# Scores prepared between projection blocks, softmax sums taken from a node's last edge, and GpSimd's gather loop written out, in a graph attention and expert kernel

## The chip, the core and the metric

The kernel runs on one core of one Trainium2 chip. The metric is the device time of one execution in microseconds (us). TensorE, VectorE, ScalarE, GpSimd and SyncE appear in the profile as PE (PEld for its weight loads), DVE, ACT, POOL and SP; "SPq" marks an instruction of SyncE's queue that issues a transfer.

## The reference

```
N, E, H, C = 3125 nodes, 50000 edges sorted by dst, 4 heads, 256 channels
xp    = layernorm(x) @ W                      # 3125 x 1024
a_src = sum_c xp * att_src ; a_dst likewise   # one score per node and head
edges += self loops (node n to node n)
e     = leaky_relu(a_src[src] + a_dst[dst], 0.2)
m     = segment_max(e, dst) ; ee = exp(e - m[dst]) ; z = segment_sum(ee, dst)
x1    = x + relu(segment_sum(xp[src] * ee / z[dst], dst) + bias)
out   = x1 + experts(layernorm(x1))           # 8 experts, 781 tokens each, 1024 -> 512 -> 1024
```

## The kernel before

Everything is in stages that end in a barrier: each `nc.Block()` starts on every engine when the one before is over on all. 128 partitions (P) hold either 128 nodes of one of 25 node blocks (NB) or 392 edges each (EC).

- **setup** makes constants: `iota` (0 to 3199 in each partition), `ident`, `pcol`.
- **stage_order** loads the edges, checks that they are sorted (a sort in an If that is not taken follows), and loads W as a high and a low part.
- **stage_nodes** loops over the 25 blocks. TensorE does `transposes(b+1)` and then `project(b)`; VectorE does `normalise(b)`, then `out(b-2)` (bias and the eight score sums, which go to `atab`), then some work on the sorted edges that a small table of block numbers assigns (`ROWS_AT`, `BEFORES`, `STARTS_AT`, `CNT_AT`, `PATHS`, `ENDS_AT`): where each node's edges start (`start`, `start_i`), and the list of 220 items. SyncE loads x four blocks ahead (`load(b)`), stores blocks of xp (`store(b)`) and, at block `STARTS_AT + 2`, writes `start` to memory, waits for it and reads it back shifted.
- **stage_scores** gives each edge its source's score. At its start VectorE fills `zeros`, splits the source index in a low part (`src_lo`, transposed on TensorE, written as `low_t` and read back broadcast as `spread`, in seven pieces) and a high part, makes three bf16 parts of the score table and the one-hot `high`. The loop then has 98 steps of four columns: `low_hot` (DVE), `pick` (12 matmuls, then a product with `high` on DVE), and `total` (a reduce over the 25 blocks). GpSimd scatters `atab` to each node's first edge in `laid_scores`; after the loop VectorE fills these eight values along the node's edges (`edge_d`: scans, a carry over partitions through TensorE, a combination).
- **stage_weights** takes the segment maximum with two scans and carries (`carried`), the exponentials for the edge and for the node itself, splits both in three bf16 parts (`PARTS`), and writes one record of 20 numbers per edge (`rec_all` to `edge_records`).
- **stage_messages** has 220 items of 256 edges, each with one node block. Per item: SyncE loads the records; VectorE computes row numbers (`index`, L1004 and L1007), the one-hot of the destination (`weigh`, L987, whose `iota` slice depends on a register loaded with `value_load`), and adds the item's sums to `big` (L996) and `acc_side` (L998); GpSimd gathers 2 x 128 rows of xp, after a small instruction, `gate`, that carries the waits (its loop has registers); ScalarE makes eight weighted one-hots (L973); TensorE multiplies 16 times for the messages (L1033) and twice for the side sums (L1036: sum of weights, the node's own weight, a count). Rows and records have eight buffers, the sums two, the one-hots four.
- **stage_residual**, **stage_select** and **stage_experts** are not touched but for the start of the first, which builds `rz` and `wself` from `acc_side`.

`own.link(x)` waits for x at once; `own.add(x)` does not.

## Time and profile before

| what | value |
|---|---|
| median of 3 runs | 2392.12 us (2391.74 to 2392.78) |
| profiled execution | 2391.39 us, its span 2389.6 us |
| PE, DVE, ACT, POOL busy | 85%, 61%, 36%, 30% of the span |
| mean granted TensorE clock | 0.873 of full speed |
| stages, us from the span's start | order to 31, nodes to 342, scores to 531, weights to 598, messages to 1407, residual to 1561, select to 1706, experts to the end |

A row of a timeline reads: start, duration, engine, line, instruction, output and inputs by name, count, and in brackets the idle time before it and what ended it. Buffers cut out of `big` appear under that name in the early stages. A row of a group gives count, busy time, mean duration in ns, and the idle time of the engine before the group's instructions with its releaser. A duration overlaps the start of the next one by up to 0.1 us on VectorE, so starts are compared where a sum matters.

### The profile page before, as it was taken

How to read it: one execution, taken by the hardware profiler on the slowest of the kernel's cores; microseconds unless marked ns; L12 is line 12 of the kernel's file. 1: busy time of each engine (PE TensorE's matmuls, PEld its weight loads, DVE VectorE, ACT ScalarE, POOL GpSimd, SP SyncE). 2: the span in 40 equal slices, each digit the busy share in tenths (PEclk: the TensorE clock that was granted, in tenths of full speed). 3: DMA queues.
4: the chain of work that ended last, by engine and by line, in shares of the span. 5: the costliest groups of instructions: out<-in, count | busy, mean ns of one | idle time of the engine just before them, and what ended most of it. 6: DMA issues, size and time to landing. Idle time of an engine off the chain costs nothing. (4 is left out here: it accounts for less than half of the span.)

```text
span 2389.6 us, 38676 instructions
## 1 busy us (share of the span) xinstructions
PE 2022.7 (85%) x10755; PEld 1744.6 (73%) x10755; DVE 1463.0 (61%) x3236; ACT 858.3 (36%) x2237; POOL 706.6 (30%) x895
## 2 busy tenths in 40 slices
PE   3999967740799999999999969921599999999997
PEld 3888856630688888888888859920488888888885
DVE  5777869998455555555555569678633443343341
ACT  2111100013566666666666657600122222222220
POOL 0400014000666666666666610000112222322222
PEclk9999985555899999999999975555599999999999
DMA  4422323201788888888888759550335544655443
GB/s 182 166 95 63 101 106 113 88 0 67 272 267 262 263 264 263 268 274 261 264 262 263 265 185 320 201 216 0 124 118 149 124 125 125 159 108 139 111 85 54
DMA packets 156669, 404.83 MB, mean 169 GB/s; under 512 B 58004, under 2 KB 58900, under 8 KB 155200
## 3 DMA queue, kind: packets, MB, share of 16 engines
q0 software_dynamic: 80096, 261.17, 36.4%
q1 hardware_dynamic: 76080, 141.33, 16.9%
q10 hardware_dynamic: 432, 1.57, 0.2%
q8 instruction: 32, 0.52, 0.1%
q14 instruction: 29, 0.24, 0.0%
HBM read 359.13 MB, written 70.74 MB: 180 GB/s over the span
## 5 line engine op out<-in xcount | busy, mean ns | idle before, releaser
L1033 PE MATMUL msg<-rows,hot 128*128 128x256 f32 x3520 | 791.8, 385 | 62.8 <-DMA rows<-xp_rows,rows_i 62.8
L1033 PEld LDWEIGHTS msg<-rows,hot 128*128 128x128 f32 x3520 | 652.3, 190 | 142.9 <-issue 62.9
L973 ACT ACTIVATE hot<-one,rec 128x128 f32<-128x128 bf16 x1760 | 537.7, 388 | 285.9 <-DVE one L987 285.9
L960 POOL DMA_INDIRECT rows<-xp_rows,rows_i x440 | 438.7, 997 | 185.1 <-issue 182.7
L996 DVE TENSOR_TENSOR big<-big,msg 128x1024 f32 x220 | 268.7, 1221 | 155.7 <-PE side L1036 150.2
L102 POOL TENSOR_TENSOR gate<-gate 1x1 f32<-1x1 f32 x284 | 52.0, 183 | 579.7 <-DVE e_out L1601 364.3
L987 DVE TENSOR_SCALAR one<-iota,rec 128x128 bf16 x440 | 110.9, 294 | 165.2 <-issue 163.9
L1601 DVE TENSOR_SCALAR e_out<-e_op,e_pr 128x1024 f32<-128x1024 f32 (+1 forms) x56 | 71.8, 1282 | 196.5 <-PE e_op L1662 192.6
L756 PE MATMUL pick_ps<-table,low_hot 128*128 128x100 bf16 x1176 | 115.4, 284 | 48.6 <-DVE low_hot L682 48.6
L756 PEld LDWEIGHTS pick_ps<-table,low_hot 128*128 128x128 bf16 x1176 | 94.4, 140 | 69.9 <-issue 45.3
L1626 ACT CAST e_x_high<-e_tp 128x512 fp32r<-128x512 f32 (+1 forms) x112 | 55.4, 535 | 220.7 <-PE e_tp L1654 220.7
L1662 PE MATMUL e_op<-w_high,e_hidden_high 128*128 128x512 f32 (+1 forms) x448 | 126.5, 404 | 7.6 <-DVE e_hidden_low L1585 7.6
L1583 DVE CAST e_hidden_high<-e_hidden 128x392 fp32r<-128x392 f32 x64 | 23.4, 366 | 174.8 <-ACT e_hidden L1635 174.8
L1618 ACT CAST w_high<-w_raw 128x2048 fp32r<-128x2048 f32 x32 | 60.4, 1914 | 191.7 <-DMA w_raw<-in_L_ffn_w 154.2
L1662 PE MATMUL e_op<-w_high,e_hidden_low 128*128 128x512 f32 (+1 forms) x448 | 122.3, 394 | 0.0
L1662 PE MATMUL e_op<-w_low,e_hidden_high 128*128 128x512 f32 (+1 forms) x448 | 122.0, 394 | 0.0
L1635 ACT ACTIVATE e_hidden<-e_hp 128x392 f32<-128x392 f32 x64 | 31.8, 498 | 217.8 <-PE e_hp L1662 217.8
L1543 POOL DMA_INDIRECT out_rows<-e_out,e_idx x56 | 98.7, 1762 | 31.9 <-issue 25.4
L1662 PE MATMUL e_hp<-e_x_high,w_high 128*128 128x390 f32 (+1 forms) x512 | 103.5, 344 | 0.5 <-DVE e_x_low L1574 0.5
L653 POOL DMA_INDIRECT laid_scores<-atab,start_i x25 | 32.4, 1297 | 241.0 <-DMA laid_scores<-big 233.7
L1662 PE MATMUL e_hp<-e_x_low,w_high 128*128 128x390 f32 (+1 forms) x512 | 102.3, 342 | 0.0
L562 PE MATMUL pp<-w_high,x_high 128*128 128x512 f32 x400 | 102.0, 397 | 0.0
(286 smaller groups left out, 2997.2 us busy)
## 6 DMA issues: line engine op xcount, KB each, us to landing
w_raw<-in_L_ffn_w SPq DMA_DIRECT2D x32, 1024.0 KB, 6.1
xp_rows<-big SPq DMA_DIRECT2D x25, 512.0 KB, 2.9
r_xn<-xp_rows SPq DMA_DIRECT2D x25, 512.0 KB, 6.0
spread<-low_addresses SPq DMA_DIRECT2D x7, 1792.0 KB, 6.5
big<-in_x SPq DMA_DIRECT2D x24, 512.0 KB, 5.6
r_x<-in_x SPq DMA_DIRECT2D x24, 512.0 KB, 4.9
xn_rows<-r_xn SPq DMA_DIRECT2D x24, 512.0 KB, 3.8
out_rows<-big SPq DMA_DIRECT2D x1, 12288.0 KB
```

The source lines that it names most:

```text
L562: t = nc.tensor.matmul(pp[i][:, c:c + 512], s[i][:, k * P:(k + 1) * P], w[:, k, c:c + 512], start=(m == 0 and k == 0), stop=(m == len(pass ...
L756: m = nc.tensor.matmul(pick_ps[i][:, c, :], hot[i][:, c, :], part[k][:].rearrange("p b h -> p (b h)"), start=(k == 0), stop=(k == 2))
L960: nc.gpsimd.indirect_dma_start(got[q][:, k, :], None, g.xp[:, :], bass.IndirectOffsetOnAxis(rows_i[q][:, k:k + 1], 0), bounds_check=NP - 1 ...
L973: ins = nc.scalar.activation(hot[q % HB][:, k, h, :], one[q % HB][:, k, :], ACT.Copy, scale=rec[q][:, k, h:h + 1])
L987: nc.vector.tensor_scalar(one[q % HB][:, k, :], nodes, rec[q][:, k, DST_AT:DST_AT + 1], None, ALU.is_equal).then_inc(one_done, 1)
L996: nc.vector.tensor_tensor(at, at, msg[q % 2][:], ALU.add).then_inc(added, 1)
L1033: nc.tensor.matmul(msg[q % 2][:, h * C:(h + 1) * C], hot[q % HB][:, k, h, :], got[q][:, k, h * C:(h + 1) * C], start=(k == 0), stop=(k == ...
L1543: nc.gpsimd.indirect_dma_start(out[:, :], bass.IndirectOffsetOnAxis(idx[i][0:size(t), t:t + 1], 0), ob[t % 2][0:size(t), :], None, bounds_ ...
L1601: v.tensor_scalar(ob[j][0:size(t), :], op[j][0:size(t), :], pr[i][0:size(t), t:t + 1], None, ALU.mult).then_inc(o_scaled, 1)
L1618: nc.scalar.copy(piece_of(w1h if j < 2 else w2h, j), raw[j % 2][:]).then_inc(wh_done, 1)
L1626: nc.scalar.copy(xh[:, k:k + 4, t * P:t * P + wide(t)], tp[u % 2][:, :, 0:wide(t)]).then_inc(xh_done, 1)
L1662: m = nc.tensor.matmul(dst, left(a, k), right(b, k), start=(n == 0 and k == 0), stop=(n == len(passes) - 1 and k == tiles - 1))
```

## The change

Side sums go: a message item has 16 matmuls, one accumulation, and records of 8 numbers. The maximum `most` and the running sum of weights `total` are kept per edge in a new array `mz`; GpSimd fetches a node's pair from its last edge (`end_i`) with 25 extra gathers (`NODES_AT`) among the message items. A node's own weight is computed per node (`own_e`, `wself`). GpSimd's message loop is written out over constants, without `gate`. The one-hot is made from the fixed first 128 numbers of `iota` and a base per item. `iota` shrinks to 256 columns. From stage_scores to the node loop move: the fill of `laid_scores` (now by ScalarE, four transfers), the split of the source index, `low_t`, the first piece of `spread`, the one-hot `high` (now bf16, in quarters) and the marks of segment ends. The score table and `picked` are laid out head first, so that `total` reads neighbouring numbers. The fill along a node's edges (`filled`) has four values instead of eight, and is used a second time, in stage_weights, for the sum. The diff, cut to its core:

```diff
-REC = 20
-W_AT, DST_AT, SRC_AT, SUMMED_AT, BLOCK_AT = 0, 4, 5, 6, 19
+REC = 8
+W_AT, DST_AT, SRC_AT, BLOCK_AT = 0, 4, 5, 6
...
+    g.iota = sb("iota", [P, IOTA])
...
+        BEFORES = {8 + n: (4 * n, 4 * n + 4) for n in range(6)}
+        STARTS_AT, CNT_AT, LOW_AT, ITEMS_AT = 14, 15, 17, 20
+        PATHS = {16: 0, 17: PATH, 18: 2 * PATH, 19: 3 * PATH}
+        HIGHS = {20: 0, 21: QC, 22: 2 * QC, 23: 3 * QC}
...
+                        sp.wait_ge(zero_done, 2)
+                        for n in range(4):
+                            sp.dma_start(g.laid.rearrange("(p n) r -> p (n r)", p=P)[:, n * ZERO:(n + 1) * ZERO], zeros).then_inc(zero_out, 16)
+                    if b == LOW_AT + 2:
+                        sp.wait_ge(lt_copied, 1)
+                        sp.dma_start(g.low.rearrange("(t c) p -> c t p", t=4), low_t[0:QC, :, :]).then_inc(low_out, 16)
+                    if b == LOW_AT + 4:
+                        sp.wait_ge(low_out, 16)
+                        sp.dma_start(g.spread0.rearrange("p n e -> p (n e)"), g.low[0:PIECE, :].rearrange("c p -> (c p)").unsqueeze(0)
+                                     .broadcast_to([P, PIECE * P])).then_inc(spread_in, 16)
...
+                def marks():
+                    own.add(v.tensor_scalar(g.same[:], g.nf[:], -1.0, 1.0, ALU.mult, ALU.add))
+                    own.add(v.tensor_tensor_scan(g.seen_f[:], g.nf[:], g.nf[:], 0.0, ALU.max, ALU.max))
+                    own.link(v.tensor_tensor_scan(g.seen_l[:, ::-1], g.nl[:, ::-1], g.nl[:, ::-1], 0.0, ALU.max, ALU.max))
+
+                def marked():
+                    own.add(v.tensor_tensor_scan(g.unseen[:], g.same[:], g.same[:], 1.0, ALU.mult, ALU.min))
+                    for t in (g.seen_f, g.seen_l, g.nf, g.nl):
+                        own.add(v.tensor_scalar(t[:], t[:], NEG, None, ALU.mult))
+                    own.wait()
...
+                    own.add(v.tensor_tensor(before[:], start[:], after[:], ALU.is_equal))
+                    own.link(v.tensor_scalar(after[:], after[:], -1.0, None, ALU.add))
+                    for t in (start, after):
+                        own.add(v.scalar_tensor_tensor(out=t[:], in0=before[:], scalar=float(BEYOND), in1=t[:], op0=ALU.mult,
+                                                       op1=ALU.add))
+                    own.wait()
+                    own.add(v.tensor_copy(g.start_i[:], start[:]))
+                    own.link(v.tensor_copy(g.end_i[:], after[:]))
+
+                def sources():
+                    own.link(v.tensor_scalar(part_i, g.src_i[:], P - 1, None, ALU.bitwise_and))
+                    v.tensor_copy(src_lo, part_i).then_inc(src_lo_done, 1)
+                    dve.wait_ge(src_lo_done, 1)
+                    own.link(v.tensor_scalar(part_i, g.src_i[:], P.bit_length() - 1, None, ALU.logical_shift_right))
+                    own.link(v.tensor_copy(src_hi, part_i))
+
+                def highs(a):
+                    v.tensor_tensor(g.high[:, a:a + QC, :], src_hi[:, a:a + QC].unsqueeze(2).broadcast_to([P, QC, NB]),
+                                    g.iota[:, 0:NB].unsqueeze(1).broadcast_to([P, QC, NB]), ALU.is_equal).then_inc(high_done_, 1)
...
+                    if b == 5:
+                        marks()
+                    if b == 6:
+                        marked()
                     if b in BEFORES:
...
                     if b == CNT_AT:
                         steps_at()
+                        sources()
                     if b in PATHS:
                         path(PATHS[b])
-                    if b == ENDS_AT:
+                    if b == LOW_AT:
+                        dve.wait_ge(lt_done, 1)
+                        v.tensor_copy(low_t[0:QC, :, :], lps[0:QC, :, :]).then_inc(lt_copied, 1)
+                    if b == ITEMS_AT:
+                        items()
+                    if b in HIGHS:
+                        highs(HIGHS[b])
+                    if b == ITEMS_AT + 1:
                         ends()
...
+                    if b == STARTS_AT:
+                        act.wait_ge(lines_read, NB + 1)
+                        cells = zeros.rearrange("p (n r) -> p n r", r=2 * H)
+                        for at, value in ((0, NEG), (H, 0.0)):
+                            nc.scalar.activation(cells[:, :, at:at + H], g.iota[:, 0:H].unsqueeze(1).broadcast_to([P, ZERO // (2 * H), H]),
+                                                 ACT.Copy, bias=value, scale=0.0).then_inc(zero_done, 1)
...
+def filled(v, dve, own, out, inp, same, unseen, ends, ends_in, ends_done, row2, tps, shifted, run, run_in, carry_done, carry, cps):
+
+
+
+
+    for r in range(H):
+        own.add(v.tensor_tensor_scan(out[:, :, r], same[:], inp[:, :, r], 0.0, ALU.mult, ALU.add))
+    own.wait()
+    own.add(v.tensor_copy(ends[:, 0, :], out[:, EC - 1, :]))
+    own.link(v.tensor_copy(ends[:, 1, :], unseen[:, EC - 1:EC].broadcast_to([P, H])))
+    v.engine_nop().then_inc(ends_in, 1)
+    dve.wait_ge(ends_done, 1)
+    own.link(v.tensor_copy(row2[:], tps[:]))
+    own.add(v.memset(shifted[:], 0.0))
+    own.link(v.tensor_tensor_scan(run[:], row2[:, 1, :], row2[:, 0, :], 0.0, ALU.mult, ALU.add))
+    own.link(v.tensor_copy(shifted[:, 1:P], run[:, 0:P - 1]))
+    v.engine_nop().then_inc(run_in, 1)
+    dve.wait_ge(carry_done, 1)
+    own.link(v.tensor_copy(carry[:], cps[:]))
+    for r in range(H):
+        own.add(v.scalar_tensor_tensor(out=out[:, :, r], in0=unseen[:], scalar=carry[:, r:r + 1],
+                                       in1=out[:, :, r], op0=ALU.mult, op1=ALU.add))
+    own.wait()
...
+        spread = [g.spread0] + [sb(f"spread{i}", [P, PIECE, P], BF16)[:] for i in range(1, 3)]
+        part = [sb(f"table{i}", [P, H, NB], BF16) for i in range(3)]
...
+        picked = [sb(f"picked{i}", [P, BATCH, H, NB]) for i in range(2)]
...
+                for r in range(1, RING):
...
-                pool.wait_ge(zero_out, 16)
...
-                own.link(v.tensor_scalar(part_i[:], g.src_i[:], P - 1, None, ALU.bitwise_and))
-                v.tensor_copy(src_lo[:], part_i[:]).then_inc(src_lo_done, 1)
...
-                own.link(v.tensor_tensor(high, src_hi[:].unsqueeze(2).broadcast_to([P, EC, NB]),
-                                         g.iota[:, 0:NB].unsqueeze(1).broadcast_to([P, EC, NB]), ALU.is_equal))
...
+                    v.tensor_tensor(picked[i][:], pick_ps[i][:].rearrange("p n (h b) -> p n h b", h=H),
+                                    high[:, bass.ds(s * BATCH, BATCH), :].unsqueeze(2).broadcast_to([P, BATCH, H, NB]),
...
-                                    picked[i].rearrange("p n b h -> p n h b"), AX.X, ALU.add).then_inc(edge_s_done, 1)
+                                    picked[i][:], AX.X, ALU.add).then_inc(edge_s_done, 1)
...
-                for r in range(2 * H):
-                    own.add(v.tensor_tensor_scan(g.edge_d[:, :, r], same[:], g.edge_d[:, :, r], 0.0, ALU.mult, ALU.add))
...
+                filled(v, dve, own, g.edge_d[:, :, H:2 * H], g.edge_d[:, :, H:2 * H], same, unseen, ends, ends_in, ends_done, row2, tps, shifted,
+                       run, run_in, carry_done, carry, cps)
...
-                carried(0, fmax, a_s, nf, seen_f, EC - 1, False)
+                own.add(v.tensor_scalar(block_of[:], cur, 1.0, None, ALU.mult))
+                own.link(v.tensor_tensor(bmax[:], a_s, d_s, ALU.max))
+                v.tensor_scalar(block_of[:], block_of[:], P.bit_length() - 1, None, ALU.logical_shift_right).then_inc(blocks_done, 1)
+                carried(0, fmax, bmax, nf, seen_f, EC - 1, False)
...
+                own.add(v.tensor_tensor(most, bmax[:], d_d, ALU.add))
+                own.link(v.tensor_tensor(ew[:], a_s, d_d, ALU.add))
+                for t in (most, ew[:]):
+                    own.add(v.scalar_tensor_tensor(out=t, in0=t, scalar=SLOPE, in1=t, op0=ALU.mult, op1=ALU.max))
...
+                own.link(v.tensor_tensor(ew[:], ew[:], most, ALU.subtract))
                 v.engine_nop().then_inc(e_in, 1)
...
-                for a, b in rec_halves:
-                    for n in range(PARTS):
-                        parts = [summed[:, a:b, at + n * H:at + (n + 1) * H] for at in (0, SELF_AT)]
-                        for t, part in zip((ew, sw), parts):
-                            own.add(v.tensor_copy(part, t[:, a:b, :]))
-                        own.wait()
-                        if n < PARTS - 1:
-                            for t, part in zip((ew, sw), parts):
-                                own.add(v.tensor_tensor(t[:, a:b, :], t[:, a:b, :], part, ALU.subtract))
-                            own.wait()
-                    v.engine_nop().then_inc(rec_done, 1)
...
+                own.link(v.tensor_tensor(g.own_e[:], g.atab[:, :, 0:H], g.atab[:, :, H:2 * H], ALU.add))
+                own.link(v.scalar_tensor_tensor(out=g.own_e[:], in0=g.own_e[:], scalar=SLOPE, in1=g.own_e[:], op0=ALU.mult, op1=ALU.max))
+                own.add(v.memset(g.node_mz[:, :, H:2 * H], 0.0))
+                own.add(v.tensor_copy(g.node_mz[:, :, 0:H], g.own_e[:]))
+                dve.wait_ge(e_done, 1)
+                filled(v, dve, own, total, rec[:, :, W_AT:W_AT + H], g.same, g.unseen, ends, ends_in, ends_done, row2, sum_tps, sum_shifted,
+                       sum_run, run_in, carry_done, sum_carry, sum_cps)
+                v.engine_nop().then_inc(mz_done, 1)
...
+                nc.scalar.copy(rec[:, :, DST_AT:DST_AT + 1], cur.unsqueeze(2)).then_inc(fixed, 1)
+                nc.scalar.copy(rec[:, :, SRC_AT:SRC_AT + 1].bitcast(I32), g.src_i[:].unsqueeze(2)).then_inc(fixed, 1)
+                act.wait_ge(blocks_done, 1)
+                nc.scalar.copy(rec[:, :, BLOCK_AT:BLOCK_AT + 1], block_of[:].unsqueeze(2)).then_inc(fixed, 1)
+                nc.scalar.activation(rec[:, :, REC - 1:REC], cur.unsqueeze(2), ACT.Copy, scale=0.0).then_inc(fixed, 1)
+                nc.scalar.activation(g.big[:], g.iota[:, 0:1].unsqueeze(2).broadcast_to([P, NB, D]), ACT.Copy, scale=0.0).then_inc(zeroed, 1)
+                act.wait_ge(zeroed, 1)
...
-                for n, (a, b) in enumerate(rec_halves):
-                    sp.wait_ge(rec_done, n + 1)
-                    sp.dma_start(g.rec.rearrange("(p n) r -> p n r", p=P)[:, a:b, :], rec[:, a:b, :]).then_inc(rec_out, 16)
...
+                sp.wait_ge(fixed, 4)
+                sp.wait_ge(e_done, 1)
+                sp.dma_start(g.rec.rearrange("(p n) r -> p n r", p=P), rec[:]).then_inc(rec_out, 16)
+                sp.wait_ge(mz_done, 1)
+                sp.dma_start(g.mz.rearrange("(p n) r -> p n r", p=P), mz[:]).then_inc(mz_out, 16)
+                sp.wait_ge(rec_out, 16)
+                sp.wait_ge(mz_out, 16)
...
-                nc.gpsimd.memset(g.gate[0:1, 1:2], 0.0).then_inc(gated, 1)
...
-                def gather(i, t, q, first):
-                    if not first:
+                for i in range(ITEMS):
+                    q = i % GB
+                    if i >= GB:
                         pool.wait_ge(sums_done, i - GB + 1)
                     pool.wait_ge(index_done, i + 1)
-                    gate(nc, g, gated, i)
                     for k in range(SUB):
                         nc.gpsimd.indirect_dma_start(
                             got[q][:, k, :], None, g.xp[:, :], bass.IndirectOffsetOnAxis(rows_i[q][:, k:k + 1], 0),
                             bounds_check=NP - 1, oob_is_err=False).then_inc(got_in[q], 16)
-                each(pool, gather)
+                    if i in NODES_AT:
+                        b = NODES_AT[i]
+                        nc.gpsimd.indirect_dma_start(
+                            g.node_mz[:, b, :], None, g.mz[:, :], bass.IndirectOffsetOnAxis(g.end_i[:, b:b + 1], 0),
+                            bounds_check=NC * CH - 1, oob_is_err=False).then_inc(node_in, 16)
+                pool.wait_ge(node_in, 16 * NB)
 
...
-                    b = dve.value_load(g.blk_i[0:1, bass.ds(i, 1)], min_val=0, max_val=NB - 1)
-                    nodes = g.iota[:, bass.ds(b * P, P)]
                     dve.wait_ge(rec_in[q], 16 * (t + 1))
...
-                        nc.vector.tensor_scalar(one[q % HB][:, k, :], nodes, rec[q][:, k, DST_AT:DST_AT + 1], None,
-                                                ALU.is_equal).then_inc(one_done, 1)
+                        nc.vector.tensor_scalar(one[q % HB][:, k, :], g.iota[:, 0:P], base_f[:, bass.ds(i, 1)],
+                                                rec[q][:, k, DST_AT:DST_AT + 1], ALU.add, ALU.is_equal).then_inc(one_done, 1)
 
...
                     nc.vector.tensor_tensor(at, at, msg[q % 2][:], ALU.add).then_inc(added, 1)
-                    at = g.acc_side[:, bass.ds(b, 1), :].rearrange("p a n -> p (a n)")
-                    nc.vector.tensor_tensor(at, at, side[q % 2][:], ALU.add).then_inc(added, 1)
...
+                nc.vector.tensor_scalar(base_f[:], blk_f[:], float(P), None, ALU.mult).then_inc(blk_done, 1)
...
-                            nc.tensor.matmul(msg[q % 2][:, h * C:(h + 1) * C], hot[q % HB][:, k, h, :],
-                                             got[q][:, k, h * C:(h + 1) * C], start=(k == 0), stop=(k == SUB - 1))
-                    for k in range(SUB):
-                        t_ = nc.tensor.matmul(side[q % 2][:], one[q % HB][:, k, :],
-                                              rec[q][:, k, SUMMED_AT:SUMMED_AT + SUMMED // 2].bitcast(BF16),
-                                              start=(k == 0), stop=(k == SUB - 1))
-                    t_.then_inc(sums_done, 1)
+                            ins = nc.tensor.matmul(msg[q % 2][:, h * C:(h + 1) * C], hot[q % HB][:, k, h, :],
+                                                   got[q][:, k, h * C:(h + 1) * C], start=(k == 0), stop=(k == SUB - 1))
+                    ins.then_inc(sums_done, 1)
...
+                own.link(v.tensor_tensor(wself[:], g.own_e[:], g.node_mz[:, :, 0:H], ALU.subtract))
+                v.engine_nop().then_inc(own_in, 1)
+                dve.wait_ge(own_done, 1)
+                own.link(v.tensor_tensor(rz[:], g.node_mz[:, :, H:2 * H], wself[:], ALU.add))
...
+                act.wait_ge(own_in, 1)
+                nc.scalar.activation(wself[:], wself[:], ACT.Exp).then_inc(own_done, 1)
```

## Rows read from the trace of the kernel before

**Rows 1.** The message stage in a stretch: busy time of each engine, clock, DMA.

```profile
900.00:1000.00 100.00, 100.00 (x503) 85.93 (x502) 58.79 (x169) 67.93 (x224) 60.44 (x84) 1.00 0.82 266
```

**Rows 2.** Groups by line in the message stage, 620 to 1400 us.

```profile
L1033 PE MATMUL msg<-rows,hot 128*128 128x256 f32 x3477 | 780.5, 384 | 0.0
...
L960 POOL DMA_INDIRECT rows<-xp_rows,rows_i x430 | 428.5, 996 | 182.8 <-issue 181.2 <-PE side L1036 0.3 <-POOL gate L102 0.2
L996 DVE TENSOR_TENSOR big<-big,msg 128x1024 f32 x218 | 266.2, 1221 | 151.1 <-PE side L1036 145.6 <-issue 5.5
```

**Rows 3.** Timeline of one message item: TensorE's weight loads.

```profile
1103.37 0.31 PEld L1036 LDWEIGHTS side<-rec,one 128*128 128x128 bf16 x2
...
1103.62 3.32 PEld L1033 LDWEIGHTS msg<-rows,hot 128*128 128x128 f32 x16
```

**Rows 4.** Groups by line of the whole span: score loop, a path, a strided instruction.

```profile
L756 PE MATMUL pick_ps<-table,low_hot 128*128 128x100 bf16 x1176 | 115.4, 284 | 48.6 <-DVE low_hot L682 48.6
...
L695 DVE TENSOR_REDUCE edge_s<-big 128x400 f32 (+1 forms) x98 | 83.8, 856 | 0.0
...
L477 DVE TENSOR_TENSOR big<-step_at,iota 128x1320 f32<-128x1320 f32 x4 | 6.1, 1531 | 0.0
...
L831 DVE SCALAR_TENSOR_TENSOR fmax<-seen_f,carry,fmax 128x392 f32<-128x392 f32 x4 | 3.5, 950 | 0.0
```

**Rows 5.** Timeline of the start of stage_scores.

```profile
342.62 2.67 DVE L661 MEMSET big<- 128x3136 f32 x1 [2.21 <-PEq L89]
...
347.77 0.25 DVE L671 CAST table<-atab 128x100 bf16<-128x100 f32 x1
...
349.02 10.36 DVE L676 TENSOR_TENSOR big<-src_hi,iota 128x9800 f32<-128x9800 f32 x1
...
359.41 0.62 DVE L682 TENSOR_SCALAR low_hot<-spread,pcol 128x512 bf16<-128x512 bf16 x2
```

**Rows 6.** Timeline of the end of the score loop and of its stage.

```profile
513.26 0.35 DVE L721 TENSOR_SCALAR same<-first 128x392 f32<-128x392 f32 x1
...
531.64 0.36 DVE L801 TENSOR_SCALAR nf<-first 128x392 f32<-128x392 f32 x1 [0.52 <-PEq L631]
```

**Rows 7.** Timeline of stage_weights.

```profile
534.73 3.58 DVE L814 TENSOR_TENSOR_SCAN fmax<-nf,edge_s 128x392 f32<-128x392 f32 x4
...
544.64 3.58 DVE L814 TENSOR_TENSOR_SCAN bmax<-nl,fmax 128x392 f32<-128x392 f32 x4
...
570.92 1.14 DVE L852 CAST rec_all<-first 128x392 bf16<-128x392 f32 x1
...
572.31 1.51 ACT L879 ACTIVATE rec_all<-fmax 128x1568 f32<-128x1568 f32 x1
...
591.44 0.56 DVE L864 CAST rec_all<-sw 128x784 bf16<-128x784 f32 x1
...
598.66 0.28 DVE L1016 CAST item_block<-blk_i 128x220 f32<-128x220 int32 x1 [6.66 <-PEq L795]
```

**Rows 8.** Timeline of node blocks with `rows` between them.

```profile
53.43 1.02 PEld L549 LDWEIGHTS tp<-ident,big 128*128 128x128 f32 x8
...
65.20 1.02 PEld L549 LDWEIGHTS tp<-ident,big 128*128 128x128 f32 x8
...
69.52 1.89 DVE L447 TENSOR_TENSOR big<-big,node 128x1664 f32<-128x1664 f32 x1
...
77.52 0.86 PEld L549 LDWEIGHTS tp<-ident,big 128*128 128x128 f32 x8 [0.59 <-DVE big L412]
```

**Rows 9.** Timeline of SyncE's wait at block 18.

```profile
224.01 0.37 SPq L369 DMA_DIRECT2D edge_starts<-start  x1
...
239.04 0.38 SPq L372 DMA_DIRECT2D after<-edge_starts  x1
```

**Rows 10.** Timeline of setup.

```profile
1.09 2.79 POOL L116 IOTA iota_int<- 128x3200 int32 x1 [0.65 <-PEq L113]
...
4.01 1.83 DVE L124 CAST iota<-iota_int 128x3200 f32<-128x3200 int32 x1 [3.15 <-POOL pcol_int L117]
```

272 lines of the change are left out of this document (109 added, 163 removed).

## The prediction

> **What bounds the kernel now.** I read the slices of the span first: every stage ends in a barrier, so the time is a sum of stages and each has a bound of its own. Then stretches by stage, groups by line, and timelines where stages begin and end.
>
> The message stage is the longest, and TensorE sets it: in 100 us it is busy for 100.00, at the full clock (2.4 GHz), VectorE for 58.8, GpSimd for 60.4, the DMA engines for 82% [rows 1]. One item is 18 matmuls, so 503 in 100 us are 27.9 items of 3.58 us (3.59 below, over the whole stage). The two weight loads of the side start at 1103.37, the first of the next 16 at 1103.62 [rows 3]: the side costs 0.25 us, and 3.34 is left.
>
> In the score loop VectorE has no gap before its reduce, while TensorE's matmuls wait 48.6 us for VectorE; 98 steps from 359.4 to 513.3 are 1.57 us each [rows 4 to 6]. Ahead of it lie 16.8 us in which nothing but VectorE works for the path [rows 5], behind it 18.3 us of fill [rows 6], then 67.0 us of stage_weights, again VectorE [rows 7]. In the node stage TensorE is the bound and VectorE works beside it, with little room: see below.
>
> **The change part by part.**
>
> *Messages.* 220 items lose the 0.25 us between side and message loads: 55 us. What could be next? VectorE loses L998 (0.09 us from start to start, the rest overlapped) and one `value_load`. Before each L996 it stood idle 151.1/218 = 0.69 us [rows 2]; if none of that were slack, its own period would be 3.59 - 0.09 = 3.50 and the gain 20 us; if all of it is waiting and the load that goes costs nothing, it is 2.81, well under 3.34. I take 55, low end 20. GpSimd: 1.0 us per gather plus 182.8/430 = 0.43 us idle gives at most 2 x 1.42 = 2.84 us per item, with one gather more for every eighth item (0.18 us apiece), still under 3.34 [rows 2]. DMA: 82% at 3.59 becomes 88% at 3.34, with rows of 0.96 MB per item unchanged. The row buffers are eight deep, so a late gather has items of cover; if that cover were gone each lateness would be TensorE's. `gate` goes from an engine that waits anyway: nothing. The high end is 58 us (the 3.32 of the 16 loads alone per item [rows 3]).
>
> *Score loop.* `total` reduces 400 numbers in 856 ns, read 16 bytes apart. In the carry (L831), 392 numbers 16 bytes apart take 950 ns: 2.4 ns each. In a path (L477) 1320 results that lie side by side take 1531, and the 9800 of `high` 10360: 1.04 each and 157 fixed [rows 4, 5]. A reduce of 400 neighbours then takes 416 + 157 = 573, 283 less. VectorE's step falls from 1.57 to 1.29 us. But the 12 matmuls take 115.4 us / 98 = 1.18 us and start only behind `low_hot`, with a semaphore's delay; I add 0.03 for this, an estimate. I take 0.265 x 98 = 26 us. Ends: 0 if the layout isn't what costs, 0.31 x 98 = 30.
>
> The Trainium skill (page SBUF — State Buffer, the note on cachelines under Door 1) says that SBUF is read in lines of 16 bytes and that a step to a new line each time costs; the trace agrees with it by the pair of L831 and L477. Its page VectorE: DVE Perf Modes (the perf-mode tier table, and the formula of N + 151 cycles) has a reduce at one number per cycle whatever its layout, 574 ns for 400; by that alone nothing would be won here, but then 856 is unexplained.
>
> *Start of stage_scores.* From 342.6 to 359.4 VectorE clears `zeros`, splits indices, makes the table (347.77 to 349.02, 1.25 us) and `high` (10.36) [rows 5]. Only the table stays, read at wider steps: 1.6 us. 16.8 - 1.6 = 15.2 us. The second piece of `spread` is needed 14 steps (18 us) later, which hides its load.
>
> *Fill.* From 513.3 to 531.6 are 18.3 us [rows 6]; one pass with four values is what `carried` takes, 544.64 - 534.73 = 9.9 [rows 7], plus the 0.5 us barrier. Gain 8.0.
>
> *stage_weights.* Before: 531.6 to 598.7, 67.0 us. After: two `carried`, 19.8. Between 534.73 + 19.8 and 570.9 lie nine full-width instructions and two short ones in 16.4 us: 1.75 and 0.3. After has six and two: 11.1, so the exponential starts at 30.9 (was 39.3). Table load and exponential: 573.8 - 570.9 = 2.9. Then `filled` 9.9, which the single transfer of records hides under, and the transfer of `mz`: the last one of before took from 592.0 to 598.66, 6.7. Sum 50.4: gain 16.5. ScalarE's copies and its 21.5 us clear of `big` end about 25 us in, ahead of 30.9: hidden, with 5 us to spare. Ends: 13 (transfer of 10) to 18.
>
> *Node stage, the price.* How much may VectorE do between blocks? With the two instructions of `rows` (69.52 to 73.36, 3.84 us) TensorE's next transposes began at 77.52, not at 65.20 + 11.77 = 76.97, 11.77 being the block before [rows 8]. So 3.84 costs 0.55 and 3.29 nothing; directly behind a block that was late, another 0.48 is free. The moved work, block by block, in prices of like instructions (a scan 3.58/4 = 0.90 us [rows 7], 392 plain numbers at most 0.57, by the same rule, a small one 0.2): marks 2.1 and 2.1 us; four `befores` 2.7; split of indices with `steps_at` 2.6; a path 2 x 1.53 = 3.1 [rows 4]; path with `low_t` 3.8; items and a quarter of `high` 0.9 + 10.36/4 + 0.1 = 3.6; quarter and `ends` 3.8; quarters 2.7. Only three pass 3.29. The first meets TensorE while it does the four moved transposes (half of the 1.02 that eight take [rows 8], its own price), the second costs 0.3, the third 0.03. Together 0.9 us.
>
> SyncE's queue has a stall of its own: `start` is written at 224.0 and the wait ends at 239.0 [rows 9], 15 us in which no load of x goes out. Behind it now stand four more issues (1.7 us) and 1.6 MB, some 6 us at 266 GB/s, before x of the next block, which VectorE needs about two blocks and a path (23.5 + 3.1) after 223.9, at 250.5. 239.4 + 1.7 + 6 + about 2 to 5 is 249 to 252. I take 1 us, ends 0 and 5. ScalarE's two fills (1 us) fit in its idle time.
>
> *Setup.* Counting 3200 columns takes 2.79 us, converting them 1.83, both with all others waiting [rows 10]. With 256 columns I take 0.35 and 0.3: 4.0 us.
>
> *Start of stage_residual.* Seven small instructions become four and an exponential, and all end before the first rows of xp arrive: nothing. What the last item gives at its end is under 0.2 us.
>
> Sum: 55 + 26 + 15.2 + 8.0 + 16.5 + 4.0 - 0.9 - 1 = 122.8 us. The profiled execution took 2391.4 (span 2389.6 and 1.8 around it), so 2268.6; the runs' median is 0.7 above it: 2269 us.
>
> **The rivals.**
>
> *The reduce is no faster* (what costs is its 16 small outputs, or four short dimensions): all but the 26 us, 2295. For it: this reduce has a shape of its own. Against it: the other strided rows. 12%.
>
> *VectorE takes over in the message stage*: items at 3.50, 35 us less gain, 2304. For it: 0.69 us idle is not much, and early in the stage its gaps are "issue". Against it: one `value_load` goes with L998. 6%.
>
> *Slower: GpSimd's written-out loop starves TensorE.* All 440 gathers now come with waits of their own and 25 more between them. If each took twice its 1.0 us, an item would be 2 x (2.0 + 0.43) = 4.9 us, 220 x 1.27 = 279 us over today's, less the 68 won elsewhere: 2603. It decides from (3.59 + 68/220) = 3.90 us per item on. Nothing in the rows but the novelty speaks for it. 3%.
>
> *The change doesn't do what it says*: sides go but something of the moved work comes back, as a stall in the node stage of 10 us and more, by x arriving late: about 2282. 7%, inside the range below.
>
> **How the numbers follow.** 0.2%, 4.8 us, is about what a measurement of this kernel can tell from no change. The forecast with its own range, 2254 to 2284, has 70%; the reduce 12%, VectorE 6%, late x 7%, slower 3%, no net change for a reason not seen 2%. Low end: 58 and 30 instead of 55 and 26, 18 instead of 16.5, and a first gather that starts a few us sooner: 2254, rounded to 2253. The high end takes in the reduce's case: 2297. Both hold about 85% in the cases and a little less for what I have mis-sized. Faster 0.95, same 0.02, slower 0.03.
>
> **What would show it.** Messages: 3.34 us from item to item with TensorE at 100%; any idle time before L1033's successor names the new bound. Score loop: reduce at 0.57 us and steps of 1.30. stage_scores begins with its first `low_hot` 1.6 us after the barrier. stage_weights 50 us. Node blocks at 11.77 us, one of 12.3 and one of 12.1, and VectorE waiting for x at the third block after `starts` or not. The prediction is wrong if the message items stay above 3.4, or if the clock in the message stage isn't full.

## The result, and the profile after

The changed kernel takes 2298.96 us (median of 4 runs, 2296.76 to 2301.02), the kernel before beside it 2392.03: a ratio of 0.961, interval 0.9594 to 0.9627. It is 93 us faster, not 123, and lies 2 us above the top of my range. The profiled execution took 2301.0 us (span 2299.2), 90.4 less than that of before. Since stages end in barriers, the difference can be split without a rest. A stage lasts here from its first instruction, issued transfers included, to that of the next; entries are rounded to 0.1:

| stage (us) | before | after | gain forecast | gain measured |
|---|---|---|---|---|
| setup and order (end) | 31.2 | 29.1 | 4.0 | 2.1 |
| nodes | 311.4 | 312.5 | -1.9 | -1.1 |
| scores | 189.0 | 144.8 | 49.2 | 44.2 |
| weights | 67.0 | 49.4 | 16.5 | 17.6 |
| messages | 808.5 | 775.2 | 55 | 33.3 |
| residual, select | 298.9 | 298.5 | 0 | 0.4 |
| experts | 683.5 | 689.7 | 0 | -6.2 |
| sum | | | 122.8 | 90.4 |

Three rows hold the missing 32 us: messages 22, experts 6, scores 5. First the message stage as a stretch (busy time of PE, its weight loads, VectorE, ScalarE, GpSimd; clock, DMA share, GB/s), which answers to [rows 1]:

```profile
900.00:1000.00 100.00, 100.00 (x465) 87.96 (x464) 63.88 (x146) 70.94 (x232) 60.50 (x62) 1.00 0.82 270
```

TensorE is busy throughout at the full clock, as forecast, but 465 matmuls in 100 us are 29.1 items of 16, so 3.44 us each and not 3.34. The groups by line from 650 to 1280 us (busy, mean ns, idle before and what ended it), as [rows 2]:

```profile
L1088 PE MATMUL msg<-rows,hot 128*128 128x256 f32 x2921 | 630.6, 379 | 0.0
L1088 PEld LDWEIGHTS msg<-rows,hot 128*128 128x128 f32 x2920 | 554.7, 190 | 75.5
...
L1012 POOL DMA_INDIRECT rows<-xp_rows,rows_i x366 | 362.0, 989 | 241.3 <-DVE rows_i L1060 106.1 <-issue 93.5 <-PE msg L1088 41.7
L1051 DVE TENSOR_TENSOR big<-big,msg 128x1024 f32 x183 | 223.5, 1221 | 182.3 <-PE msg L1088 178.4 <-issue 3.9
L1042 DVE TENSOR_SCALAR one<-iota,item_base,rec 128x128 bf16<-128x128 f32 x364 | 110.9, 355 | 4.2
```

630.6 us for 2921 matmuls are 215.9 ns each, 16 of them 3.45 us. VectorE still waits 1.0 us per item for TensorE (178.4/183), so nothing has taken TensorE's place; it is TensorE's own pace that was taken for shorter than it is. A timeline of 8 us shows no break at the item's border:

```profile
999.73 8.58 PE L1088 MATMUL msg<-rows,hot 128*128 128x256 f32 x39
```

The score loop, groups by line, as [rows 4]:

```profile
L811 PE MATMUL pick_ps<-table,low_hot 128*128 128x100 bf16 x1173 | 96.6, 255 | 42.0 <-DVE low_hot L758 41.3
...
L765 DVE TENSOR_TENSOR picked<-pick_ps,big 128x400 f32<-128x400 f32 x97 | 55.5, 572 | 7.1 <-PE pick_ps L811 5.4
L771 DVE TENSOR_REDUCE edge_s<-picked 128x400 f32 (+1 forms) x96 | 53.6, 559 | 0.0
```

The reduce is at 559 ns (573 forecast, 856 before). But VectorE now waits for TensorE as well as TensorE for VectorE. VectorE's timeline at the start, the end of the loop and the end of the stage, as [rows 5, 6]:

```profile
341.60 0.25 DVE L749 CAST table<-atab 128x100 bf16<-128x100 f32 x1 [1.88 <-PEq L87]
...
342.92 0.83 DVE L758 TENSOR_SCALAR low_hot<-big,pcol 128x512 bf16<-128x512 bf16 x2
...
476.10 3.56 DVE L673 TENSOR_TENSOR_SCAN edge_d<-same,edge_d 128x392 f32<-128x392 f32 x4
...
486.40 0.36 DVE L894 TENSOR_SCALAR block_of<-dst_f 128x392 int32<-128x392 f32 x1 [0.52 <-PEq L724]
```

The first comparison comes 1.3 us after the stage's start (16.8 before, 1.6 forecast). The fill lasts 10.3 (18.4 before, 10.4 forecast). The loop between them lasts 133.2 us, 1.36 per step, where 1.30 was forecast. The end of stage_weights, as [rows 7]:

```profile
518.83 1.51 ACT L927 ACTIVATE rec_all<-ew 128x1568 f32<-128x1568 f32 x1
...
530.24 0.32 SPq L949 DMA_DIRECT2D edge_most_and_sum<-most_and_sum  x1
...
535.86 0.28 DVE L1069 CAST item_block<-blk_i 128x220 f32<-128x220 int32 x1 [5.70 <-PEq L863]
```

From the stage's first instruction (486.4) the exponential ends after 33.9 us (33.8 forecast), the last sums after 43.8, and the last transfer takes 5.6. Last the start of the experts, which no row stood for. GpSimd's queue after, then before:

```profile
1609.51 0.09 POOL L1570 MEMSET gate<- 1x1 f32 x1 [319.44 <-POOLq L1338]
1619.43 0.18 POOL L100 TENSOR_TENSOR gate<-gate 1x1 f32<-1x1 f32 x1 [9.83 <-issue]
1619.79 3.08 POOL L1578 DMA_INDIRECT xg<-xn_rows,e_idx  x1 [0.18 <-POOL gate L100]
```

```profile
1707.52 0.18 POOL L102 TENSOR_TENSOR gate<-gate 1x1 f32<-1x1 f32 x1 [1.34 <-DVE e_pr L1561]
1708.20 0.95 POOL L1529 DMA_INDIRECT xg<-xn_rows,e_idx  x1 [0.49 <-issue]
```

`gate` is one addition of one number. Before, it runs 1.34 us after the instruction ahead of it; after, 9.83 us, with nothing in the profile that it waits for, though the stage's code is the same in both. The first token gather starts 10.3 us into the stage instead of 2.1, those behind it come 10 us late, and the experts end 6.2 us later.

### The profile page after: what moved, and what is told of

Read it like the earlier page. It is cut to its first block and busy times, and to the rows that moved or that the text cites. A ratio compares the mean times of both kernels' runs of the same rounds, so it can differ in the third digit from the quotient of the medians.

```text
span 2299.2 us, 35828 instructions
## 1 busy us (share of the span) xinstructions
PE 1975.5 (86%) x10318; PEld 1719.5 (75%) x10318; DVE 1423.3 (62%) x2998; ACT 860.6 (37%) x2242; POOL 680.0 (30%) x699
## 5 line engine op out<-in xcount | busy, mean ns | idle before, releaser
L1088 PE MATMUL msg<-rows,hot 128*128 128x256 f32 x3520 | 761.7, 380 | 21.2 <-ACT hot L1030 21.2
L1088 PEld LDWEIGHTS msg<-rows,hot 128*128 128x128 f32 x3520 | 669.9, 190 | 112.7 <-ACT hot L1030 21.2
L1051 DVE TENSOR_TENSOR big<-big,msg 128x1024 f32 x220 | 268.6, 1221 | 226.1 <-PE msg L1088 221.9
L100 POOL TENSOR_TENSOR gate<-gate 1x1 f32<-1x1 f32 x64 | 11.7, 183 | 462.4 <-DVE e_out L1650 363.8
L1042 DVE TENSOR_SCALAR one<-iota,item_base,rec 128x128 bf16<-128x128 f32 x440 | 134.6, 355 | 4.7
L811 PE MATMUL pick_ps<-table,low_hot 128*128 128x100 bf16 x1176 | 96.8, 255 | 42.0 <-DVE low_hot L758 41.3
L811 PEld LDWEIGHTS pick_ps<-table,low_hot 128*128 128x128 bf16 x1176 | 79.2, 124 | 59.8 <-issue 24.0
L1711 PE MATMUL e_hp<-e_x_high,w_low 128*128 128x390 f32 (+1 forms) x512 | 101.7, 340 | 0.0
```

The lines of the kernel that those rows point to most:

```text
L811: m = nc.tensor.matmul(pick_ps[i][:, c, :], hot[i][:, c, :], part[k][:].rearrange("p h b -> p (h b)"), start=(k == 0), stop=(k == 2))
L1042: nc.vector.tensor_scalar(one[q % HB][:, k, :], g.iota[:, 0:P], base_f[:, bass.ds(i, 1)], rec[q][:, k, DST_AT:DST_AT + 1], ALU.add, ALU.is ...
L1051: nc.vector.tensor_tensor(at, at, msg[q % 2][:], ALU.add).then_inc(added, 1)
L1088: ins = nc.tensor.matmul(msg[q % 2][:, h * C:(h + 1) * C], hot[q % HB][:, k, h, :], got[q][:, k, h * C:(h + 1) * C], start=(k == 0), stop= ...
L1711: m = nc.tensor.matmul(dst, left(a, k), right(b, k), start=(n == 0 and k == 0), stop=(n == len(passes) - 1 and k == tiles - 1))
```

## The experiments

Each kernel is the kernel after with the edit shown (shortened), except e1, which is an edit of the kernel before. The last column is the ratio to the kernel before, measured beside each, as a 95% interval. The stage lengths are as in the table above (the message item is the distance from the second item's first matmul to the last item's, over 218):

| kernel | order | scores | message item | messages | experts | time, us | ratio to before |
|---|---|---|---|---|---|---|---|
| before | 24.5 | 189.0 | 3.591 | 808.5 | 683.5 | 2392.03 | 1 |
| after | 26.4 | 144.8 | 3.453 | 775.2 | 689.7 | 2298.96 | 0.9594 to 0.9627 |
| e1 side out of before | 24.7 | 188.9 | 3.459 | 779.9 | 685.0 | 2363.79 | 0.9861 to 0.9894 |
| e2 224 columns | 25.9 | 143.6 | | 697.3 | 691.4 | 2222.86 | one run |
| e3 early gate | 24.6 | 145.4 | | 775.0 | 683.0 | 2293.01 | 0.9569 to 0.9601 |
| e4 seven buffers | 24.5 | 134.9 | | 776.1 | 689.6 | 2289.84 | 0.9553 to 0.9585 |
| e5 old table order | 26.3 | 165.8 | | 776.0 | 689.6 | 2323.55 | one run |
| e6 two parts | 25.7 | 135.8 | | 775.9 | 689.2 | 2292.71 | one run |
| e7 24 transposes | 24.6 | 144.0 | | 775.8 | 689.1 | 2299.41 | 0.9598 to 0.963 |
| e8 together | 26.4 | 134.9 | | 775.3 | 683.5 | 2285.54 | 0.9533 to 0.9565 |
| e9 after again | 26.3 | 143.1 | 3.459 | 777.3 | 690.1 | 2299.77 | 0.9601 to 0.9627 |
| e10 side put back | 24.4 | 143.2 | 3.590 | 806.3 | 689.1 | 2329.78 | one run |
| e11 46 transposes | 24.4 | 145.5 | 3.453 | 776.3 | 690.2 | 2301.53 | 0.9605 to 0.9635 |
| e12 both | 24.8 | 134.9 | 3.453 | 776.8 | 682.9 | 2284.18 | 0.9534 to 0.956 |

### What the side costs: e1, e10, e2

e1 (the kernel before):

```
                     for k in range(SUB):
-                        t_ = nc.tensor.matmul(side[q % 2][:], one[q % HB][:, k, :], rec[...], ...)
                     t_.then_inc(sums_done, 1)
...
-                    nc.vector.tensor_tensor(at, at, side[q % 2][:], ALU.add).then_inc(added, 1)
```

> The kernel before, with the two side matmuls of each item and the addition of their result left out (the side sums stay zero, so the weights that are divided by are not the reference's). By the prediction the side costs 0.25 us per item: items go from 3.59 to 3.34 us, and the message stage loses 55 us, 808 to about 753. The rival, formed from the trace after: a matmul of 256 columns starts 0.2153 us after the one ahead of it whatever surrounds it, so 16 of them take 3.445 us, the side costs 0.14 to 0.16 us, and the stage loses only 31 to 35 us, to about 775. A third, that the loss is due to the written-out gathers or to the slower comparison with two scalars of the kernel after: then this kernel, which has neither, comes near 3.34.

Measured: 3.459 us per item and 779.9 us, 28.6 less. This kernel leaves the side sums out, and has neither the written-out gathers nor the slower comparison, yet comes to the same item as the kernel after (3.453, and 3.459 in its second profile, e9), so neither of these is the cause. The side costs 0.13 us.

e10 puts two such matmuls into the kernel after:

```
+                    for k in range(SUB):
+                        ins = nc.tensor.matmul(side[q % 2][:], one[q % HB][:, k, :], g.iota[:, 0:13].bitcast(BF16), ...)
                     ins.then_inc(sums_done, 1)
```

> The kernel after, with two small matmuls of 26 columns put back at the end of each message item, on constants and with a result that nobody reads. By the prediction they cost 0.25 us per item and the stage goes from 775 to 830 us; by what the first experiment showed (3.459 without them, 3.591 with them) 0.13 to 0.14 us, 3.59 per item, and a stage of 804 to 806 us. If VectorE's side additions, which do not come back here, were part of the 0.13, it is less.

Measured: 3.590 us and 806.3, 31.1 more than the kernel after. From both sides it is 0.13 to 0.14 us, and all of it is TensorE's. Timeline of e10:

```profile
1002.96 0.31 PEld L1092 LDWEIGHTS side<-iota,one 128*128 128x128 bf16 x2
1003.17 0.20 PE L1092 MATMUL side<-iota,one 128*128 128x26 bf16 x2
1003.20 3.32 PEld L1089 LDWEIGHTS msg<-rows,hot 128*128 128x128 f32 x16
1003.23 3.70 PE L1089 MATMUL msg<-rows,hot 128*128 128x256 f32 x16
...
1006.79 0.30 PEld L1089 LDWEIGHTS msg<-rows,hot 128*128 128x128 f32 x2
```

It is the picture of [rows 3], and the last row is what I hadn't looked at. Two loads of 0.19 us in 0.30 us: the second starts 0.11 us after the first, where the others start 0.216 after the one ahead of them, (3.32 - 0.30)/14. So sixteen loads in 3.32 us hold one short step, right behind the side. It stands there in all 176 items from 650 to 1280 us, of this kernel and of the kernel before alike (108 ns), and without the side it is gone: all but one of the 2918 steps of the kernel after in that stretch are long. Taking the side out gives back the 0.244 us between its first load and the next message load, but the short step grows by 0.216 - 0.108, and 0.137 us is left. The item is 16 x 0.2158, not the side's distance less. Why the step behind the side is short, the traces don't say.

e2 changes the length of the matmuls:

```
-    ins = nc.tensor.matmul(msg[q % 2][:, h * C:(h + 1) * C], hot[...], got[q][:, k, h * C:(h + 1) * C], ...)
+    ins = nc.tensor.matmul(msg[q % 2][:, h * C:h * C + 224], hot[...], got[q][:, k, h * C:h * C + 224], ...)
```

> The kernel after, with 224 instead of 256 columns in each message matmul (32 features of each head are left out of the sums, and of the addition behind them). If the columns set TensorE's pace, start to start goes from 215 to about 188 to 190 ns (7/8, where the weight loads of 190 ns each would begin to count) and the item from 3.45 to 3.0 to 3.05 us, the stage from 775 to about 685 us. If VectorE, GpSimd or the transfers already set the item, it stays at 3.4 and more. If the loads of 190 ns set it, likewise 3.4.

Its groups, 700 to 1200 us:

```profile
L1089 PE MATMUL msg<-rows,hot 128*128 128x224 f32 x2584 | 495.5, 354 | 4.9 <-ACT hot L1031 4.7
L1089 PEld LDWEIGHTS msg<-rows,hot 128*128 128x128 f32 x2583 | 485.9, 190 | 14.1 <-ACT hot L1031 10.9 <-issue 1.9 <-DVE big L1052 0.9
```

500 us for 2584 matmuls are 193.5 ns each, 3.10 per item (3.0 to 3.05 expected), the stage 697.3 (685). The columns set the pace at 256; at 224 the loads are busy for 97% and seem to be next (4.9 of the 500 us are waits for ScalarE and others). So neither GpSimd nor the transfers would have stood in the way down to 3.1 us, and VectorE hardly: its addition is shorter here too, 1088 instead of 1221 ns, but it still waited 0.35 us per item for TensorE (56.9 us in 161 items). The Trainium skill (page TensorE: Matmul & The Clock Gate, section Back-to-back issue gap) says that the spacing follows from load and matmul together, and gives N/2.4 + 2.5 ns for one alone at the full clock, 109 ns at 256 columns. The trace has 215.9 at 256 columns of f32, about twice that. An estimate from its formula, with a column term doubled to fit (no figure of the section says so): 215.8 at 256 and 189.2 at 224 columns, where 193.5 was measured, with the loads nearly full.

### Where the experts lost 6 us: e3

```
+                nc.gpsimd.tensor_tensor(g.gate[0:1, 1:2], g.gate[0:1, 0:1], g.gate[0:1, 0:1], ALU.add)
                 pool.wait_ge(node_in, 16 * NB)        # end of the message stage
```

> The kernel after, with one small addition on GpSimd behind its last gather of the message stage, so that the first such addition of the program no longer falls at the start of the experts. If the 9.8 us ahead of that first addition is a cost of its being the first, the experts' first gather of tokens comes about 8 us earlier, the expert stage goes from 689.7 back to 683.5 us, and the whole is 6 to 7 us shorter (ratio to after 0.997). The rival, that the token gather waits for the weight transfers ahead of it: no change.

GpSimd's queue in e3, in the message stage, then at the experts:

```profile
1297.25 0.18 POOL L1020 TENSOR_TENSOR gate<-gate 1x1 f32<-1x1 f32 x1 [8.59 <-issue]
```

```profile
1609.20 0.18 POOL L100 TENSOR_TENSOR gate<-gate 1x1 f32<-1x1 f32 x1 [1.34 <-DVE e_pr L1611]
1609.92 1.19 POOL L1579 DMA_INDIRECT xg<-xn_rows,e_idx  x1 [0.53 <-issue]
```

The pause moved with the first addition and is 8.6 us where nobody waits for it, and the first token gather starts 2.1 us into the stage again. The experts take 683.0 (683.5 in the kernel before), against 689.1 to 691.4 in the nine profiles of kernels without the edit that keep `gate` out of the message stage. In the kernel before, the first addition is that of the first item's gather, 7.23 us after GpSimd's memset, while the first records were still being loaded:

```profile
598.62 0.09 POOL L952 MEMSET gate<- 1x1 f32 x1 [207.44 <-POOLq L795]
605.94 0.18 POOL L102 TENSOR_TENSOR gate<-gate 1x1 f32<-1x1 f32 x1 [7.23 <-DVE rows_i L1007]
```

There it cost about 3 us, as the traces have it: the first row numbers are there 3.3 us into the stage before and 3.1 after, the first gather starts at 7.7 and 4.0, the first message matmul at 15.0 and 11.9. (No run takes `gate` alone out of the kernel before.) The change took `gate` out of the messages, won these 3 and paid 6 at the next use. The Trainium skill (page GPSIMD Engine Reference, section 2.1 Instruction dispatch) says that the first call of a freshly loaded kernel of this engine pays about 6 us with no instruction to be seen. The traces agree in kind, not in size. Less the 1.3 us that GpSimd waits for other reasons at the experts, and the 3.2 us until the first row numbers in the kernel before, they show 8.5 us after, 8.6 in e3 and 4.0 before.

### Why the score step stayed above VectorE's own time: e4, e6, e5

e4: `low_hot` gets seven buffers and is issued a step earlier, VectorE's loop is written out.

```
-        hot = [sb(f"low_hot{i}", ...) for i in range(2)]
+        hot = [sb(f"low_hot{i}", ...) for i in range(7)]
...
-                        low_hot(s, ...); pick(s - 1, ...); total(s - 2, ...)
+                        low_hot(s + 1);  pick(s - 1, ...); total(s - 2, ...)
```

> The kernel after, with seven buffers instead of two for the comparison result of the score loop, and each comparison issued one step earlier (VectorE's loop written out). If VectorE and TensorE hold each other up (VectorE idle 7 us for TensorE, TensorE 41 us for VectorE), the step goes from 1.354 us to VectorE's own 1.25 to 1.28 and the loop becomes 7 to 10 us shorter. If TensorE at half clock with its 1.18 us of matmuls and the semaphore is the bound by itself, or the written-out code costs as much, it stays at 1.35.

```profile
L805 PE MATMUL pick_ps<-table,low_hot 128*128 128x100 bf16 x1176 | 78.7, 226 | 49.3 <-DVE picked L769 40.1 <-DVE low_hot L762 7.9
...
L769 DVE TENSOR_TENSOR picked<-pick_ps,big 128x400 f32<-128x400 f32 x98 | 54.9, 560 | 1.5 <-PE pick_ps L805 1.2
```

VectorE's waits go from 7.1 to 1.5 us, the step to 1.22 us (reduces at 401.06, 402.28 and 403.50), the stage to 134.9. e6 leaves the buffers and shortens TensorE's work by a third (`for k in range(2)` instead of 3).

> The kernel after, with two instead of three parts of the score table multiplied (8 instead of 12 matmuls per step; the third part, the lowest bits of the scores, is left out). If it is the length of TensorE's work at half clock that lengthens the step beyond VectorE's 1.22 (as the deeper buffers brought it to), the step falls to 1.22 to 1.25 without them, and the loop from 133 to about 121 us. If the hand-over itself costs (waits and the branch of VectorE's loop), it stays above 1.30.

Scores 135.8, VectorE's wait 0.9 us. Three stretches from 350 to 400 us, of e6, of the kernel after and of e5, show the clock beside it (the third column from the end):

```profile
350.00:400.00 50.00, 33.89 (x320) 25.21 (x320) 49.95 (x119) 0.00 (x0) 18.40 (x19) 0.50 0.34 123
```

```profile
350.00:400.00 50.00, 35.34 (x447) 28.79 (x448) 48.12 (x113) 0.00 (x0) 18.67 (x19) 0.74 0.26 96
```

```profile
350.00:400.00 50.00, 37.35 (x382) 30.42 (x379) 50.00 (x97) 0.00 (x0) 19.05 (x20) 0.50 0.25 96
```

With eight matmuls VectorE is full (49.95) even at half clock. With twelve, 1.18 us at half clock and the hand-over come to about 1.40 (`pick` begins at 399.70, 401.12, 402.50 and 403.90), more than VectorE's 1.22, so it is TensorE's step (VectorE 48.12); in the stretches with the full clock it is VectorE's again, and the mean over the loop is 1.36, its start and end included. Over the whole loop of the kernel after a step takes 1.26 us on average where the clock is full and 1.39 where it is half. Both edits remove the excess, so it takes TensorE's work at half clock and the short lead of its comparisons (two buffers, each filled only in its own step) together. e4 changes three things at once (number of buffers, order of issue, written-out loop) and no run separates the first two; the written-out loop is worth 0.9 us at most, since e6 does without it and comes within that of e4.

e5 puts back only the order of the table's dimensions.

```
-        picked = [sb(f"picked{i}", [P, BATCH, H, NB]) ...]     # reduce over neighbours
+        picked = [sb(f"picked{i}", [P, BATCH, NB, H]) ...]     # reduce over numbers 16 bytes apart
```

> The kernel after, with only the order of the two dimensions of the score table taken back (block, then head), so that the reduce again reads numbers 16 bytes apart. By the prediction the reduce goes from 559 back to 856 ns and VectorE alone needs 1.54 to 1.57 us per step: the loop grows by 98 times 0.2, about 20 us (not by 26, since the step after is 1.354 and not VectorE's own 1.25). The rival, that the layout isn't what costs: the reduce stays at 560 and the loop at 133 us.

```profile
L771 DVE TENSOR_REDUCE edge_s<-picked 128x400 f32 (+1 forms) x96 | 81.9, 853 | 0.0
```

Scores 165.8, 21.0 more; the reduce 853 ns. The layout costs the reduce 294 ns, about what the prediction said (283).

### The first message items: e7, e11

```
+                for _ in range(24):                    # e11: 46
+                    nc.tensor.transpose(warm[:], g.ident[:], g.ident[:])
                 each(pe, sums)
```

> The kernel after, with 20 transposes of a constant at TensorE's end of stage_weights and 24 ahead of its first message item, results unused, so that TensorE isn't idle in the 20 us before the messages. In the kernel after the clock rises 14 us after the first message matmul, and until then an item takes about 4.3 instead of 3.45 us. If the clock is granted by what TensorE did before, it is up when the first item begins and the message stage is 2 to 3 us shorter. The rival, that only the message matmuls raise it, or that the first items wait for their rows anyway: no change, within 1 us.

> As the earlier kernel with transposes ahead of the messages, whose 24 transposes were over 6.8 us before the first item, so that the clock had fallen again; now 46, to last until the item. If the clock of the first item is what makes it 5.3 instead of 3.45 us, the second item begins up to 1.8 us sooner. The rival: the second item waits for its gathered rows until 17.2 us after the stage's start whatever the first does; no change.

Neither gains (stages 775.8 and 776.3, ratios as the kernel after). The ground of the first expectation was misread: in the kernel after the clock is 0.50 until 551 and 0.97 in 551 to 554, so only the first item, 5.3 us, is slow; the second already takes 3.45. In e7 the transposes ended at 538.5 and the clock was down again. In e11 they ended at 541.4:

```profile
540.00:545.00 5.00, 1.42 (x14) 1.18 (x11) 1.37 (x6) 1.75 (x6) 3.78 (x5) 1.00 0.93 299
545.00:548.00 3.00, 2.25 (x5) 1.85 (x6) 1.75 (x8) 2.02 (x8) 2.39 (x3) 0.53 1.01 315
```

It was 1.00 until 545.15 and 0.50 from there, 0.6 us ahead of the first item (545.75) and through nearly all of it. So an item that starts at the full clock has not been tried. TensorE's timeline, after and e11:

```profile
547.67 8.69 PE L1088 MATMUL msg<-rows,hot 128*128 128x256 f32 x31 [21.16 <-ACT hot L1030]
```

```profile
545.75 10.45 PE L1092 MATMUL msg<-rows,hot 128*128 128x256 f32 x33 [4.33 <-ACT hot L1034]
```

The rival, that the second item waits for its rows, is settled by these lines: from the first item into the second there is no gap. The second begins at 552.96 after and at 552.37 in e11, 0.22 us behind the last matmul of the first, and its rows had landed at 549.7 and 548.7. It is the first item at half clock (0.43 us per matmul, then 0.22 once the clock has risen) that holds it back. What a full clock would give is by estimate 5.3 less 16 x 0.2158, so 1.8 us: in the kernel after the rows had landed before the second item would then begin (551.1).

### Together, and the kernel after once more: e8, e12, e9

> The kernel after with the deeper buffers of the score loop (10 us), the early addition on GpSimd (6 to 7 us), the transposes ahead of the messages (2 to 3 us) and the first item's comparison moved ahead of the record indices of items 1 to 3 (0 to 1 us). If these are independent, as stages that end in barriers should be, the sum is 18 to 21 us: 2278 to 2281 us.

> The kernel after with the deeper buffers of the score loop, the early addition on GpSimd and the longer row of transposes: 9.9 and 6.4 us less than the kernel after, and 0 to 1.8: 2281 to 2283 us.

e8 came to 2285.5, 4.5 us above its expected range, e12 to 2284.2, 1 us above. Score stage and experts are in both what the single edits gave (134.9, and 683.5 and 682.9). The transposes and the earlier comparison add nothing: in e8 the first item began 1 us sooner into the stage and its second no sooner, since the clock rose only at 543.35, with the first item nearly over (537.62 to 543.97). e12 beats both kernels: 0.9547 of before, 15.6 us less than the kernel after in the same group of runs.

> The kernel after, unchanged, beside the kernels of this group. Its order stage took 26.4 us in its first profile and 24.5 to 26.4 in the experiments, where nothing of it was changed, against 24.5 and 24.7 in two profiles of the kernel before. If that is chance, this profile may show either, and the median comes out at 2297 to 2300 us again; the expert stage stays at 689 to 691 us.

e9: 2299.77, order 26.3, experts 690.1. Over the twelve profiles with the short iota the order stage took 24.4 to 26.4 us, over the two with the long one 24.5 and 24.7. In the profile of after, ScalarE waits 8.13 us for the first rows of W, in e3 6.95, with issues at the same time. What makes the difference wasn't found.

## Why the prediction was wrong

**Messages, the step that failed** ("the side costs 0.25 us, and 3.34 is left"; 55 us, low end 20): the side costs 0.13 to 0.14 us (e1, e10), 3.45 is left, and 220 items give 30 us. I took the distance between two weight loads for the price of what lies between them, and so missed that the second message load behind the side comes 0.108 us sooner than its like. The right measure is the period of the message matmuls that have only their like around them, 0.2158 us, and 16 of them are 3.45 us. With that the sign that the prediction gave of its being wrong, items above 3.4 us, came true. The other limits were judged rightly: none was reached at 3.1 us but the loads' (e2), and VectorE as the new bound, the rival of 3.50, isn't what happened, though its time of 2304 is near. The stage's start gave 3.1 us more.

**A cost that the sum lacked: the experts**, -6.2 us. "`gate` goes from an engine that waits anyway: nothing" was true of its 0.18 us and not of the pause ahead of the first one, which stands in the trace of before at 598.7 to 605.9 and which I didn't price (e3).

**Score loop**, 26 us forecast, 20.7 measured. The reduce term was right (e5, 559 ns). VectorE's own step, forecast at 1.29 us, is 1.26 by e4's loop (9.9 us shorter than after's 133.2, over 98 steps). The 0.03 us allowed for TensorE behind `low_hot` rested on no row and was mis-sized: it is 0.10 (9.9/98; e4, and 0.09 by e6). The other end of this term, 0.31 a step, was more than the reduce could give (0.283). Start of stage_scores 15.5 (15.2) and fill 8.1 (8.0) were right.

**stage_weights**: 17.6 (16.5); the last transfer took 5.6 us, not 6.7. **Node stage**: -1.1 (-1.9). The late blocks are the second (0.5 us) and one that holds the four moved transposes (12.64 us and the next 11.63, instead of two of 11.77). VectorE did wait for x at the third block after `starts`, 1.07 us, but TensorE had that much to spare (its blocks there take 11.63 and 11.79):

```profile
226.12 1.29 DVE L439 BATCH_NORM_STATS2 ln_stats<-big 128x6 f32<-128x512 f32 x2 [1.07 <-DMA big<-in_x]
```

**Setup**: the order stage does begin 4.0 us sooner (2.73, was 6.73), but in this profile it took 1.9 longer; in six of the twelve profiles of its kind it took what it took before (24.4 to 24.8). The cause is open.

**The other rivals** fell: the reduce is faster by its layout (e5), and the written-out gathers starve nobody (GpSimd busy for 60.5% of the stretch, TensorE for all of it).

**The range** held one of the large terms at its bad end, not two terms short and an item missing: 22 + 5 + 6 us, and 2 of the order stage, less 2 that went the other way (weights, nodes, residual).

## What to carry to other kernels

Price an instruction taken out of a pipelined engine by the period of those that stay, start to start of like ones far from the gap, never by the distance across it. Where an edit removes every use of an operation from a stage, look for a pause ahead of the program's first use: here it didn't go, it moved to the next one, and a use placed in idle time earlier hid it. When one engine's step is cut to near the other's, two buffers, each filled only in its own step, can be too few: here the step of 1.36 us was longer than either engine's own (1.26, and 1.18 at half clock).

## What the hardware showed unexpectedly

- GpSimd's first small addition of a program came 7.2 us after the instruction ahead of it in the kernel before and 7.7 in e1, 9.4 to 10.4 in the nine kernels whose first one is at the experts, and 7.6 to 8.6 in e3, e8 and e12. The second one of the kernel before came 0.03 us behind the gather ahead of it, that of e3 1.3 us behind a memset.
- In the score loop TensorE's granted clock changed between its two levels, 1.2 and 2.4 GHz, again and again: in 350 to 400 us 0.74 on average in the kernel after (35.3 us busy, 447 matmuls), 0.50 throughout in e5 (37.4 us, 382) and in e6 (33.9 us, 320).
- In e11 the clock fell at 545.15, 3.7 us after the transposes had ended and 0.6 us ahead of the first message item, and came back at 551.98.
- The comparison with two per-partition scalars takes 355 ns where that with one took 291 to 294 (128 numbers, bf16 out).
- Reading 400 numbers 16 bytes apart costs a reduce 853 to 856 ns, side by side 553 to 559.
